# The first group of values moved behind the fifth set of transposed scores, next to the second group

**Profile.** One profiled execution on the slowest core, in us unless ns is written; L12 is line 12 of the kernel. 1 busy time (PEld: TensorE's weight loads), 2 busy tenths in 40 slices (PEclk: granted clock), 3 DMA queues, 4 the chain that ended last, 5 costly groups with the idle time before them and its releaser, 6 DMA issues.

```text
span 263.1 us, 5737 instructions
## 1 busy us (share of the span) xinstructions
PE 227.1 (86%) x1957; PEld 161.1 (61%) x1968; DVE 181.3 (69%) x396; ACT 125.6 (48%) x244; POOL 109.7 (42%) x195
## 2 busy tenths in 40 slices
PE   0486977997999999999999999999999999879874
PEld 0146536754876687668756876687668666545533
DVE  1957776699868786888678777977797778430251
ACT  3515230847363846374637463756475544146100
POOL 2424130268038803870387138613861483076030
PEclk9999985899999999999999999999999999988997
DMA  6950000000000010001000100000000001000101
GB/s 209 280 172 0 2 1 0 5 2 2 2 5 2 1 43 5 2 0 41 4 0 0 42 2 0 10 33 2 0 22 23 0 0 39 10 0 0 42 0 40
DMA packets 6105, 6.88 MB, mean 26 GB/s; under 512 B 427, under 2 KB 5675, under 8 KB 6092
## 3 DMA queue, kind: packets, MB, share of 16 engines
q1 hardware_dynamic: 5804, 5.92, 6.9%
q10 hardware_dynamic: 288, 0.79, 0.8%
HBM read 4.34 MB, written 2.10 MB: 24 GB/s over the span
## 4 chain that ended last, share of the span: by engine, by line
PE 55%; DVE 27%; issue 9%; ACT 3%; POOL 2%; DMA 2%; DVEq 0%; POOLq 0%; ACTq 0%
PE c_ps L946 12%; DVE neg_max L671 9%; PE a_ps L807 8%; PE score_ps L877 7%; PE pv_ps L927 7%; PE score_ps L871 6%; PE scoret_ps L904 4%; PE a_ps L858 3%; DVE xn L547 3%; PE c_ps L773 3%; PE score_ps L858 2%; POOL rstd L387 2%; DVE x L716 2%; DVE stats L553 2%; ACT probs L494 2%
## 5 line engine op out<-in xcount | busy, mean ns | idle before, releaser
L494 ACT ACTIVATE probs<-scoret_ps 128x512 f32<-128x512 f32 x96 | 52.5, 603 | 44.6 <-PE scoret_ps L904 44.5
L671 DVE TENSOR_REDUCE neg_max<-score_ps 128x2 f32<-128x512 f32 (+1 forms) x96 | 61.6, 682 | 12.2 <-PE score_ps L877 12.0
L395 POOL TENSOR_SCALAR_AFFINE_SELECT probs<-probs 128x256 f32<-128x256 f32 (+1 forms) x96 | 46.8, 506 | 18.8 <-ACT probs L494 18.1
L385 POOL TENSOR_SCALAR rstd<-mean_var 128x2 f32<-128x2 f32 x17 | 3.3, 192 | 107.0 <-DVE mean_var L556 107.0
L871 PE MATMUL score_ps<-mask_bf,ident_bf 128*128 128x256 bf16 (+1 forms) x88 | 20.8, 312 | 9.5 <-DVE neg_max L671 7.9
L904 PE MATMUL scoret_ps<-q_t,k_t 64*128 64x256 f32 (+1 forms) x256 | 25.2, 296 | 3.7 <-ACT probs L494 3.6
L877 PE MATMUL score_ps<-k_t,q_t 48*128 48x128 f32 (+1 forms) x256 | 27.3, 312 | 0.0
L877 PEld LDWEIGHTS score_ps<-k_t,q_t 48*128 48x128 f32 x256 | 18.3, 189 | 13.9 <-issue 13.9
L927 PE MATMUL pv_ps<-probs,v 128*32 128x128 f32 (+1 forms) x512 | 26.4, 336 | 0.0
L904 PEld LDWEIGHTS scoret_ps<-q_t,k_t 64*128 64x128 f32 x256 | 18.3, 188 | 9.3 <-ACT probs L494 6.2
L485 ACT CAST q_t<-a_ps 128x512 fp32r<-128x512 f32 x16 | 9.4, 589 | 28.4 <-PE a_ps L858 28.4
(11 more groups left out here) (109 smaller groups left out, 471.0 us busy)
## 6 DMA issues: line engine op xcount, KB each, us to landing
xs<-in_L_attn_x SPq DMA_DIRECT2D x8, 256.0 KB, 7.3
out_y<-xs SPq DMA_DIRECT2D x8, 256.0 KB, 2.2
wqkv<-in_L_attn_w_qkv ACTq DMA_DIRECT2D x2, 384.0 KB, 4.7
qkv_bias<-in_L_attn_b_qkv SPq DMA_DIRECT2D x1, 384.0 KB, 7.3
wo<-in_L_attn_w_o SPq DMA_DIRECT2D x1, 256.0 KB, 7.5
wf<-in_L_ffn_weight SPq DMA_DIRECT2D x1, 256.0 KB, 9.0
q_t<-max_t SPq DMA_DIRECT2D x16, 16.0 KB
const<-in_consts SPq DMA_DIRECT2D x1, 176.0 KB, 4.7
```

Of the source, the lines that this page charges most:

```text
L395: nc.gpsimd.affine_select(out=blk, in_=blk, compare_op=ALU.is_ge, fill=0.0, base=0, pattern=[[0, blk.shape[1]], [1, P]], channel_multiplie ...
L494: nc.scalar.activation(probs[n // 6][:, n % 6, :], scoret_ps[n % 2][:], ACT.Exp).then_inc(exp_done, 1)
L671: nc.vector.tensor_reduce(neg_max[:, t, r, pairs.start:pairs.stop], score_ps[r][:].rearrange("p (h k) -> p h k", k=keys), AX.X, ALU.max, n ...
```

**Timings so far.**

| What | Before |
|---|---|
| median of 3 runs | 266.3 us (266.22 to 266.32) |
| span of the profiled execution | 263.1 us |
| TensorE (PE) busy | 227.1 us, 86% |
| VectorE (DVE) busy | 181.3 us, 69% |
| ScalarE (ACT) busy | 125.6 us, 48% |
| GpSimd (POOL) busy | 109.7 us, 42% |
| mean granted TensorE clock | 0.966 of full speed |

**Reference program.**

```python
qkv = layernorm(x) @ w_qkv + b_qkv            # per head: q, k, v of width 16
q, k = rope(q), rope(k)
logits = causal(q @ k.T / 4)                  # masked entries: -9e15
x = x + (softmax(logits) @ v) @ w_o + b_o
scale = mean(abs(w)); w_t = clip(round(w / (scale + 1e-10)), -1, 1) * scale
x = x + layernorm(x) @ w_t.T + ffn_bias
```

**Change tried.** One call is moved down by four lines. The first group of values of a batch, `values` 0, ran between `scores_t` 3 and `scores` 2; now it runs after `scores_t` 4, directly ahead of `values` 1. `busy_end` and `busy_start` act in the first and last turns only. No other engine's program changes.

```diff
@@ -1006,11 +1006,11 @@
                 do(first(z), busy_start, 2)
                 do(c, xn2_transpose)
                 do(b, scores_t, 3)
-                do(b, values, 0)
                 do(a, scores, 2)
                 do(b, scores_t, 4)
                 do(final(c), busy_end, 9)
                 do(first(a), busy_start, 5)
+                do(b, values, 0)
                 do(b, values, 1)
                 do(a, scores, 3)
                 do(b, scores_t, 5)
```

**Estimate beforehand.** TensorE was taken as the bound: 0.57 - 0.20 - 0.07 = 0.30 us more a batch, 2.4 us over eight batches, of which 1.9 us was taken. Forecast 268.2 us, range 266.2 to 269.3 us.

**Effect.** The kernel now needs 0.69% more time.

| What | Before | After |
|---|---|---|
| median | 266.46 us (20 runs, 264.15 to 268.23) | 268.27 us (20 runs, 266.10 to 271.23) |
| ratio to before | | 1.0069, 95% interval 1.0039 to 1.0098 |
| span of the profiled execution | 263.1 us | 265.3 us |
| TensorE busy | 227.1 us | 227.1 us |
| VectorE busy | 181.3 us | 177.7 us |

A forecast was written before the change was run, and what follows sets the result against it.

The forecast's parts named there:

- The new gap: On TensorE ahead of the fifth transposed set: waiting for ScalarE's exponentials opens 0.57 us a batch (0.52 plus 0.05 handing on).
- The gains against it: On TensorE, two savings a batch: 0.20 us from a vanished gap and 0.07 us from joined values.
- the vanished gap ahead of the next scores: At 139.88 us: VectorE's maxima start some 0.8 us earlier and TensorE arrives later, so a 0.20 us gap goes.
- joining two sessions of values: On TensorE: 32 matmuls of values in one session take 1.51 us against 1.58 us in two, saving 0.07 us.
- the irregular first and last: First and last turns are less regular, so of 2.4 us for eight batches only 1.9 us is taken.
- Nothing took the delay back: After the moved values: copy waits for both groups anyway, next matmuls start equally later, so 0.30 us a batch stays.
- The rival that joining and fewer changes between kinds of matmul would win: On TensorE: two changes go, some 0.2 us each, and gap is shorter; batch gains 0.1 us, 265.5 us; faster by over 0.2%: 0.16.

**Why the prediction was right, and where a term was off.**

The forecast was 268.2 us, slower than 266.3; measured were 268.27 us against 266.46, a ratio of 1.0069 (1.0039 to 1.0098).

**The main cause is that the fifth set of transposed scores waits for ScalarE.** The two PSUM banks of the transposed scores are free only when the exponentials of the set before, 1.09 us, are done. Before, 0.79 us of values and 0.66 us of scores filled that time; after, 0.66 us of scores alone, and TensorE stands still for 0.58 us in each of the six full turns. With those exponentials cut to a quarter of their columns (the rest left out) the changed order's turn fell from 26.31 to 25.67 us, while the old order's stayed at 26.02 us. The same cut is worth 0.64 us in one order and nothing in the other, which is how a cost shows that one order hides and the other doesn't.

**The new gap.** The prediction made it 0.57 us, out of 0.52 us by which TensorE would come too early and 0.05 us of handing on. It measured 0.58 us. This step held.

**The gains against it.** The prediction gave 0.20 us for the vanished gap ahead of the next scores, read from the idle time in the bracket. From start to start it was 0.26 us. It gave 0.07 us for joining two sessions of values, and it was 0.14 us (0.79 + 0.79 against 1.44). It had taken its 1.51 us from the third and fourth group, which run as one session in both kernels; from start to start they do take 1.51 us, and the first two groups joined take 0.07 us less. Why is open. Both were gained, and both were sized too small.

**A term left out.** The fifth set took 0.59 us up to the values, where it took 0.49 us before: 0.10 us a turn that the prediction had no term for. It stands behind a gap now, where it stood behind scores before. It took 0.59 us as well where it stood behind values or transposes without a gap, and 0.53 us behind scores without a gap in the changed order with the shortened exponentials. The three errors nearly cancel: 0.58 + 0.10 - 0.26 - 0.14 = 0.28 us a turn where 0.30 was forecast, and 0.28 is what the six full turns lag by, each. The six turns make 1.7 us, next to the 1.8 us by which the medians differ. That the terms came out at the forecast sum is in part luck: each of the three was off by 0.06 to 0.10 us.

**The ends.** The prediction took 0.5 us off the eight turns for the irregular first and last. In the traces the first turn cost nothing (the start of the next turn's transposed scores lags by 0.40 us, as its own did by 0.39), and the last cost more than a full one, 1.67 us. The filler is needed most where no scores are left: the wait was 1.23 us there. The granted clock adds to it: over this stretch it averaged 0.55, between the 1.2 and 2.4 GHz levels, against 0.75 before, and the fifth set took 1.04 us in place of 0.61. That clock does not hang on the length of this wait: with the shortened exponentials the wait was 0.59 us, and the stretch still ran at 0.50 and took 5.88 us. All three kernels traced with values 0 behind the fifth set took 5.88 to 6.23 us in this stretch of the last turn, and all three with values 0 ahead of it 4.45 to 4.60 us. Behind it the changed kernel got 1.55 us back in the one execution traced, with the clock at 1.00 in the last 7 us against 0.74. This does not go with the order of the calls: from the last product of this stretch to the end the changed kernel took 20.81 us and the one before 22.36, but the order with values 0 between scores 2 and the fifth set 20.84, and the changed order with transposes as filler 23.09. So the 0.5 us is not borne out by either end, and that the total came within 0.1 us of the forecast is in part luck.

**Nothing took the delay back.** The lag of 0.28 us a turn stays and adds up from turn to turn, as forecast. That the later values, the copy of the output and the maxima cost nothing themselves is shown by the order that keeps values joined and late and fills the gap with four transposes: its full turn took 25.96 us, 0.35 us less than the changed one, and the 0.58 us of the gap, less 0.24 us for the neighbours that this filler parts, come to 0.34.

**The rival that joining and fewer changes between kinds of matmul would win** had something to it, as joining saved 0.14 us and not 0.07. But it asked for 0.2 us for each change, and no run shows that: the fourth set took 0.43 us whether values or scores followed it, elsewhere such a change cost about 0.1 us, and the gap was not shorter than the sum. With values 0 between scores 2 and the fifth set, both gaps went and the turn was shorter by only 0.06 us, since that order cuts the scores off from the transposed scores: the scores took 0.75 us in place of 0.66, and the fifth set 0.59 in place of 0.49. The gain that was worked out for it from the gaps alone, 0.27 us, was wrong for this reason.

**What to carry to other kernels.**

Work that seems to stand anywhere on a full engine may be what covers another engine's turn with a buffer. Before moving it, add up what is left between the producer and the next user of the same buffer, and compare it with the time of the engine in between: here 0.66 us of scores against 1.09 us of exponentials, which began 0.10 us after the scores and handed on in 0.05, so that 0.58 us were left uncovered. When filling a gap, ask also which neighbours the filler parts: scores and transposed scores next to each other were worth 0.1 us on either side. And look at the last turn by itself, where the other work that helped to cover the wait has run out.

**What the runs showed of the hardware.**

Going from matmuls on part of the array's rows to full ones and back seems to cost time that shows only from start to start; no run varied the rows alone. Scores (48 rows) took 0.66 us up to a start of transposed scores (64 rows), 0.75 us up to values (128 rows, 32 columns) and 0.76 us up to transposes (128*128). The four matmuls of the sixth set took 0.33 us behind scores, and the four of the fourth set 0.43 us behind transposes. The eight matmuls of the fifth set took 0.49 us behind scores (0.53 in the changed order with the shortened exponentials), and 0.59 us behind values, behind transposes and behind a wait.

The Trainium skill, in TensorEngine Tiling (Array Packing) under Key Properties, says that a change of the tiling mode, not just of the tile, drains TensorE. The traces agree in kind, with some 0.1 us for each such change; that a drain is what the 0.1 us are made of no run here shows.

A last point is on timing: with the same program taking 261.88 to 268.37 us, a change of 0.3 us in a turn of 26 can hide in a handful of totals, while the distance between the same set in successive turns repeats within 0.1 us (25.98 to 26.07 us in the kernel before).
